# Rings of six weight buffers in the first expert layer, and another order of the first loads and steps of two graph layers

### What does this kernel compute?

```python
def _L0_ffn_ref(x, gamma, beta, Wr, br, W1, b1, W2, b2):     # E = 8 experts, K = 2, hidden 256
    xn = (x - mu) * jax.lax.rsqrt(var + EPS) * gamma + beta
    logits = jnp.einsum('bsd,de->bse', xn, Wr) + br
    top_vals, top_idx = jax.lax.top_k(logits, K)
    w = jax.nn.softmax(top_vals, axis=-1)
    ...
    for e in range(E):
        h = jax.nn.gelu(jnp.einsum('bsd,dh->bsh', xn, W1[e]) + b1[e], approximate=False)
        y_e = jnp.einsum('bsh,hd->bsd', h, W2[e]) + b2[e]
        y = y + y_e * w_full[..., e, None]

def _L1_gnn_ref(X, A, D, ...):                                # 8 heads of 16, A = D = adj
    Q, K, V = ...                                             # X @ W + b, split into heads
    scores = jnp.einsum('bhqd,bhkd->bhqk', Q, K) / jnp.sqrt(jnp.float32(D_K))
    scores = scores - dist_scale * D[:, None, :, :]
    scores = jnp.where(A[:, None, :, :] <= 0, jnp.float32(-1000000000.0), scores)
    out = jnp.einsum('bhqk,bhkd->bhqd', jax.nn.softmax(scores, axis=-1), V)
    return out.transpose(0, 2, 1, 3).reshape(b, n, H * D_K) @ W_o + b_o

def _L2_gnn_ref(x, adj, W_msg, W_upd, bias):
    h = jnp.einsum('bnf,fu->bnu', x, W_msg)
    msg_sum = jnp.einsum('bij,biu->bju', a, h)
    messages = jnp.where(deg[..., None] > 0, msg_sum / jnp.maximum(deg, 1.0)[..., None], 0.0)
    return jax.nn.relu(jnp.einsum('bnf,fu->bnu', x, W_upd) + messages + bias)

x = x + _L0_gnn_ref(_layernorm(x), adj, ...)
x = x + _L0_ffn_ref(_layernorm(x), ...)
x = x + _L1_gnn_ref(_layernorm(x), adj, adj, ...)
x = x + _L1_ffn_ref(_layernorm(x), ...)
x = x + _L2_gnn_ref(_layernorm(x), adj, ...)
...
```

### What was edited?

In the expert layer with hidden size 256 the weight rings grow from 3 to 6 buffers and the bias ring from 4 to 7; the two layers with hidden size 512 keep theirs. In head attention the load of the first group's rows comes first, then the small rows, the four weights (in the order o, k, q, v), the second group's rows and the adjacency; VectorE combines and normalises the first group ahead of the bias work, whose scratch moves from the bank `misc` to `out`; scores of the first two batches are taken before the values and the second group's transpose. In mean messages the first group's rows and adjacency are loaded ahead of the weights, and VectorE converts an adjacency behind the normalised group in place of ahead of both.

```diff
--- before.py
+++ after.py
@@ -954,7 +954,8 @@
     W = 2 * ch * P
     SLOTS, LEAD, TURN = 4, 4, 3
     ROWS = 3 if ch == 4 else 5
-    RING, BRING, XRING = 3, 4, ROWS + 1
+    RING, BRING = (3, 4) if ch == 4 else (6, 7)
+    XRING = ROWS + 1
     HI_BY_ACT = (1, 2, 3)
     DRING = 12
     seq = list(range(PAIR_TILES))
@@ -1429,16 +1430,16 @@
 
             @block.sync
             def _(sp):
-                for k in "qkvo":
-                    sp.dma_start(w[k][:], io["L1_gnn_W_" + k]).then_inc(loaded, 16)
+                fetch.load(sp, 0)
                 for n, k in enumerate("qkvo"):
                     sp.dma_start(bias_rows[n:n + 1, :], row(io["L1_gnn_b_" + k])).then_inc(loaded, 16)
                 sp.dma_start(bo_row[:], row(io["L1_gnn_b_o"])).then_inc(loaded, 16)
                 sp.dma_start(ds[:], io["L1_gnn_dist_scale"]).then_inc(loaded, 16)
+                for k in "okqv":
+                    sp.dma_start(w[k][:], io["L1_gnn_W_" + k]).then_inc(loaded, 16)
+                fetch.load(sp, 1)
                 for u in range(2):
                     sp.dma_start(adj_i[u][:], adjg[u]).then_inc(adj_in[u], 16)
-                for g in range(2):
-                    fetch.load(sp, g)
                 route.load(sp)
                 split.load(sp)
                 for g in range(2, 4):
@@ -1507,13 +1508,13 @@
                     last.then_inc(v_copied, 1)
 
                 norm.root(act, early[0])
-                act.wait_ge(prep, 4)
                 copy_xT(0)
+                act.wait_ge(prep, 2)
                 copy_k(0)
                 mask_k(0)
                 copy_q(0)
+                norm.root(act, early[1])
                 copy_v(0)
-                norm.root(act, early[1])
                 copy_xT(1)
                 exponentials(0)
                 copy_turned(0)
@@ -1586,27 +1587,27 @@
                     dve.wait_ge(masked, 2 * n + 2)
                     dve.tensor_reduce(mx[n % 2][:], sc[n % 2][:], AX_X, ALU.max, negate=True).then_inc(max_done, 1)
 
+                fetch.combine(dve, 0, norm.stats_in)
+                norm.of(dve, early[0])
+                normalise(0)
                 dve.wait_ge(prep, 1)
-                dve.tensor_copy(nds[:], misc[:, 4:5])
-                link(dve.tensor_copy(biasT[:], misc[:, 0:4]))
+                dve.tensor_copy(nds[:], out[:, 4:5])
+                link(dve.tensor_copy(biasT[:], out[:, 0:4]))
                 link(dve.tensor_scalar(nds[:], nds[:], -1.0, None, ALU.mult))
                 dve.tensor_scalar(biasq4[:], biasT[:, 0:1], DK ** -0.5, None, ALU.mult)
                 dve.wait_ge(head_made, 5)
                 dve.tensor_copy(bv_col[:], biasT[:, 2:3]).then_inc(prep, 1)
+                penalty(0)
+                fetch.combine(dve, 1, norm.stats_in)
+                mask_k(0)
+                norm.of(dve, early[1])
+                maxima(0)
+                normalise(1)
+                maxima(1)
                 dve.wait_ge(prep, 3)
                 dve.tensor_tensor(bo_wide[:], bo_row[:].unsqueeze(1).to_broadcast([1, GB, P]),
-                                  misc[0:1, 8:8 + P].unsqueeze(1).to_broadcast([1, GB, P]), ALU.add).then_inc(prep, 1)
+                                  out[0:1, 8:8 + P].unsqueeze(1).to_broadcast([1, GB, P]), ALU.add).then_inc(prep, 1)
                 route.dve_begin(dve)
-                penalty(0)
-                fetch.combine(dve, 0, norm.stats_in)
-                norm.of(dve, early[0])
-                normalise(0)
-                fetch.combine(dve, 1, norm.stats_in)
-                norm.of(dve, early[1])
-                normalise(1)
-                mask_k(0)
-                maxima(0)
-                maxima(1)
                 for g in range(groups):
                     for b in range(GB):
                         n = g * GB + b
@@ -1684,22 +1685,22 @@
                     last.then_inc(wT_ready, 1)
 
                 pe.wait_ge(loaded, 160)
-                pe.transpose(misc[:, 0:4], bias_rows[:], c.ident[0:4, 0:4])
-                pe.matmul(misc[:, 4:5], c.ones[0:1, :], ds[:], start=True, stop=True).then_inc(prep, 1)
-                pe.wait_ge(prep, 2)
-                pe.matmul(misc[0:1, 8:8 + P], bv_col[:], w["o"][:], start=True, stop=True).then_inc(prep, 1)
-                pe.wait_ge(prep, 4)
-                route.pe_begin(pe)
+                pe.transpose(out[:, 0:4], bias_rows[:], c.ident[0:4, 0:4])
+                pe.matmul(out[:, 4:5], c.ones[0:1, :], ds[:], start=True, stop=True).then_inc(prep, 1)
                 turn(0)
                 make_k(0)
+                pe.wait_ge(prep, 2)
+                pe.matmul(out[0:1, 8:8 + P], bv_col[:], w["o"][:], start=True, stop=True).then_inc(prep, 1)
                 make_q(0)
+                take_scores(0)
                 make_v(0)
+                take_scores(1)
                 pe.wait_ge(v_copied, 1)
                 turn(1)
-                take_scores(0)
-                take_scores(1)
+                route.pe_begin(pe)
                 turn_weights(0)
                 take_scores(2)
+                pe.wait_ge(prep, 4)
                 for g in range(groups):
                     for b in range(GB):
                         n = g * GB + b
@@ -1777,13 +1778,16 @@
 
             @block.sync
             def _(sp):
+                fetch.load(sp, 0)
+                sp.dma_start(adj_i[0][:], adjg[0]).then_inc(adj_in[0], 16)
+                fetch.load(sp, 1)
                 sp.dma_start(wm[:], io["L2_gnn_W_msg"]).then_inc(loaded, 16)
                 sp.dma_start(wu[:], io["L2_gnn_W_upd"]).then_inc(loaded, 16)
                 for b in range(GB):
                     sp.dma_start(bias[:, b, :], io["L2_gnn_bias"].rearrange("(o d) -> o d", o=1)).then_inc(loaded, 16)
-                for g in range(groups):
-                    if g >= 2:
-                        sp.wait_ge(adj_ready, g - 1)
+                sp.dma_start(adj_i[1][:], adjg[1]).then_inc(adj_in[1], 16)
+                for g in range(2, groups):
+                    sp.wait_ge(adj_ready, g - 1)
                     sp.dma_start(adj_i[g % 2][:], adjg[g]).then_inc(adj_in[g % 2], 16)
                     fetch.load(sp, g)
 
@@ -1808,9 +1812,9 @@
                         act.wait_ge(x_added, g - 1)
                     act.activation(up[u][:], up_bank[:].rearrange(wide, b=GB), ACT.Copy).then_inc(h_copied, 1)
 
-                act.wait_ge(ones, 2)
                 norm.root(act, norms[0])
                 copy_xT(0)
+                act.wait_ge(ones, 2)
                 copy_h(0)
                 norm.root(act, norms[1])
                 copy_xT(1)
@@ -1841,12 +1845,11 @@
                                                  ALU.subtract, ALU.mult)
                     last.then_inc(xn_ready, 1)
 
-                adjacency(0)
-                adjacency(1)
                 for g in range(2):
                     fetch.combine(dve, g, norm.stats_in)
                     norm.of(dve, norms[g])
                     normalise(g)
+                    adjacency(g)
                 for g in range(groups):
                     u = g % 2
                     if g % 2 == 0 and g + 2 < groups:
@@ -1902,8 +1905,8 @@
                         last = pe.matmul(up_bank[:, at], xT[:, at], wu[:], start=False, stop=(b == GB - 1))
                     last.then_inc(h_ready, 1)
 
+                turn(0)
                 pe.wait_ge(loaded, 96)
-                turn(0)
                 products(0)
                 turn(1)
                 for g in range(groups):
```

### What does the profiler show before the change?

The page is one execution under the profiler, slowest core; times in us unless marked ns, Lnnn a source line. Parts: engine busy times, 40 slices in busy tenths (PEclk is TensorE's granted clock), DMA queues, the critical chain, the costliest instruction groups (busy, mean ns, idle before and its releaser), DMA issues. The chain is left out here.

```text
span 4123.6 us, 49902 instructions
## 1 busy us (share of the span) xinstructions
PE 3121.9 (76%) x14500; PEld 2383.7 (58%) x14500; DVE 2527.2 (61%) x7152; ACT 1712.7 (42%) x3200; POOL 1201.9 (29%) x1153
## 2 busy tenths in 40 slices
PE   4755664888884996757888888888888866648997
PEld 4643442665663784545666666666666643336885
DVE  5864443767763785856445555554555557757888
ACT  3642332656763784112222222222222224427886
POOL 0562443012223574002112211121122112450772
PEclk7656886878986997768888888888888877768998
DMA  4213442321100774210000000000000004113774
GB/s 126 73 45 110 127 129 68 98 90 38 35 20 26 239 245 149 77 59 1 1 0 0 0 0 0 0 0 0 0 0 0 0 21 143 44 40 97 244 247 142
DMA packets 215614, 281.94 MB, mean 68 GB/s; under 512 B 64301, under 2 KB 143555, under 8 KB 215388
## 3 DMA queue, kind: packets, MB, share of 16 engines
q1 hardware_dynamic: 188124, 223.18, 18.1%
q0 software_dynamic: 27264, 56.28, 3.9%
HBM read 195.77 MB, written 83.58 MB: 68 GB/s over the span
## 5 line engine op out<-in xcount | busy, mean ns | idle before, releaser
L1087 POOL DMA_INDIRECT rows_y<-e_yrow,e_dest x468 | 517.1, 1105 | 466.7 <-DVE e_yrow L1238 351.7
L512 POOL DMA_INDIRECT rows_x<-e_rows,e_idx_a x192 | 189.5, 987 | 863.9 <-DVEq L503 812.1
L1128 ACT ACTIVATE e_g_full<-e_hid,e_bias_t 128x512 f32<-128x512 f32 x390 | 268.8, 689 | 264.5 <-PE e_hid L1303 253.2
L1226 DVE TENSOR_TENSOR e_g_lo<-e_g_full,e_g_hi 128x512 fp32r<-128x512 f32 x454 | 293.6, 686 | 6.1 <-ACT e_g_hi L1133 1.9
L1301 PE MATMUL e_hid<-e_x_hi,e_w1t 128*128 128x512 f32 x390 | 183.7, 471 | 110.8 <-issue 83.1
L1133 ACT ACTIVATE e_g_hi<-e_g_full 128x512 fp32r<-128x512 f32 x340 | 214.9, 632 | 34.0 <-PE e_ysum L1303 12.1
L2488 POOL TENSOR_TENSOR sl_sw<-sl_sw,sl_mx 128x512 f32<-128x512 f32 x72 | 72.9, 1045 | 508.6 <-DVE sl_mx L2544 508.6
L512 POOL DMA_INDIRECT rows_x<-e_rows,e_idx_b x192 | 190.7, 993 | 58.5 <-issue 57.6
L2808 PE MATMUL sl_bank<-sl_st,sl_in_t 128*128 128x256 f32 x768 | 172.3, 381 | 0.0
L1477 ACT ACTIVATE ha_sc<-ha_sc,ha_mx 128x128 f32<-128x128 f32 x512 | 156.4, 393 | 27.9 <-DVE ha_mx L1587 27.7
L1302 PE MATMUL e_hid<-e_x_lo,e_w1t 128*128 128x512 f32 x390 | 162.8, 417 | 0.0
(11 more groups left out here) (548 smaller groups left out, 8195.1 us busy)
## 6 DMA issues: line engine op xcount, KB each, us to landing
e_w1t<-e_scr SPq DMA_DIRECT2D x78, 512.0 KB, 5.2
e_w2t<-e_scr SPq DMA_DIRECT2D x78, 512.0 KB, 3.6
e_xrow<-rows_x SPq DMA_DIRECT2D x117, 260.0 KB, 4.0
e_scr<-e_cut SPq DMA_DIRECT2D x32, 512.0 KB, 3.0
e_w1t<-e_scr SPq DMA_DIRECT2D x39, 256.0 KB, 3.0
e_w2t<-e_scr SPq DMA_DIRECT2D x39, 256.0 KB
ha_fetched<-rows_y SPq DMA_DIRECT2D x16, 512.0 KB, 4.0
mm_fetched<-rows_y SPq DMA_DIRECT2D x16, 512.0 KB
```

Of the source, the lines that this page charges most:

```text
L512: pool.indirect_dma_start(c.rows_x[:], bass.IndirectOffsetOnAxis(ap=idx[:, n:n + 1], axis=0), self.xn[:, r % RROWS * GB + b, :], None, bou ...
L1087: pool.indirect_dma_start(rows_y[:], bass.IndirectOffsetOnAxis(ap=dest[:, j % DRING, k:k + 1], axis=0), yrow[j % 2][:, k, :], None, bounds ...
L1128: act.activation(g_full[k][:], hid[k][:], ACT.Gelu, bias=biases(i)[:, j:j + 1]).then_inc(gelu_done, 1)
L1226: dve.tensor_tensor(g_lo[k][:], g_full[k][:], g_hi[k][:].bitcast(F32), ALU.subtract).then_inc(lo_done[k], 1)
```

### How fast was the old version?

| what | value |
|---|---|
| median of three runs | 4130.47 us (4125.57 to 4132.18) |
| the profiled execution: time, span | 4125.51 us, 4123.6 us |
| PE, DVE, ACT, POOL busy | 76%, 61%, 42%, 29% of the span |
| mean granted clock of TensorE | 0.815 of full speed |
| first expert layer, 400 to 500 us: PE, DVE, ACT, POOL busy | 62.54, 48.79, 34.47, 50.32 us of 100 |
| the same stretch: granted clock, DMA share, GB/s | 0.81, 0.43, 130 |

### What did the forecast say?

The prediction took the ring of three to hold back rows in the first expert layer, with GpSimd the limit afterwards. Sum: 4130 - 73 - 10 - 2 = 4045 us, 8 times in 10 between 4018 and 4082 us.

### Did it help?

The edit saved 2.8% of the run time.

| | before | changed |
|---|---|---|
| median (4 runs each, same chip) | 4128.02 us | 4016.64 us |
| profiled span | 4123.6 us | 4007.9 us |

The ratio is 0.9715, with a 95% interval of 0.9699 to 0.9732: 111 us less at the medians. The forecast was 4045 us, 85 us less; the lower end of its range, 4018 to 4082 us, lies 1.4 us above the measured time.

A forecast was written before the change was run, and what follows sets the result against it.

The forecast's parts named there:

- the next limit: First expert layer: with six buffers GpSimd's scatters set the pace, about 5.4 us a tile, 40 x 5.4 = 216 us.
- the ring's wait: First expert layer: second weights wait 184.6 us in 36 tiles for output copies, holding rows back; six buffers should remove it.
- that term: First expert layer: larger rings were to take off 73 us, out of at most 86 us.
- the bound of 86 us: First expert layer: the most that could come off, from some 302 us down to 216 us.
- TensorE's slow clock: First expert layer: expected to cost some of the 86 us, so that 73 us was taken.
- Head attention: Start of head attention: rows asked for at least 4.6 us earlier, combine no longer behind bias work and router's load; 10 us.
- Mean messages: Start of mean messages: rows loaded first, worth the issue of some six small loads; 2 us.
- The strongest way to slower: First expert layer: loads crowd scatters, 1.9 us each, stage grows 54 us, time near 4172 us; chance of slower 0.03.

### Why was the prediction right in its mechanism and wrong in its size?

**The main cause: a wait in an in-order queue, paid once per tile.** Of the 115.7 us between the two profiled executions, 101.8 us come from the first expert layer; with its larger rings alone the time fell by 103 us, from 4135.0 to 4032.1 us. In this layer one queue issues all loads in program order. Before, the load of a tile's second weights waited until the output copy of the tile three back had freed the buffer, and the next tile's first weights, whose own buffer was long free, stood behind it. The timeline of the kernel before shows one turn of this loop:

```profile
404.10 0.67 ACT L1114 ACTIVATE e_yT<-e_ysum,e_bias_t 128x512 f32<-128x512 f32 x1
404.79 0.33 SPq L1056 DMA_DIRECT2D e_w2t<-e_scr  x1
...
406.96 0.33 SPq L1042 DMA_DIRECT2D e_w1t<-e_scr  x1
...
410.16 0.77 PE L1301 MATMUL e_hid<-e_x_hi,e_w1t 128*128 128x512 f32 x1 [3.42 <-issue]
...
411.81 0.69 ACT L1128 ACTIVATE e_g_full<-e_hid,e_bias_t 128x512 f32<-128x512 f32 x1 [4.79 <-PE e_hid L1303]
...
412.40 0.68 ACT L1114 ACTIVATE e_yT<-e_ysum,e_bias_t 128x512 f32<-128x512 f32 x1
...
413.11 0.33 SPq L1056 DMA_DIRECT2D e_w2t<-e_scr  x1
```

The output copy ends at 404.77 us and the queue issues the second weights (`e_w2t`) at once; 2.2 us later it comes to the first weights (`e_w1t`); 3.2 us after that TensorE begins the tile they belong to, having stood idle for 3.42 us; ScalarE does the tile's gelu, and only behind it, in its own program order, the next output copy, for which the queue is waiting again. This turn took 8.3 us from copy to copy; from the first to the last scatter the layer's 39 tiles took 301 us, 7.7 us each.

That it is this wait and not the number of buffers was shown: with three buffers kept and only the issue order changed, so that the next tile's first weights go ahead of the second weights, the time fell from 4135.0 to 4032.6 us; with one buffer more (rings of four) it fell to 4031.0 us, with three more to 4032.1 us. All three agree within the measurement (ratios 0.9749 to 0.9757, each within 0.002). Any of them puts at least one more tile between the wait and the weights that are needed. The latency is then spread over two tiles or more, 4.2 us a tile by an estimate from the 8.3 us of this turn, and GpSimd's scatters, at 5.26 us a tile, become the limit. Rings of four would have done; the fifth and sixth buffers add nothing that can be measured.

**The mechanism and the next limit: right.** The prediction said that the ring's wait holds the rows back, that it would go, and that GpSimd would then set the pace. In the changed kernel scatters follow each other with gaps of 0.30 us, and waits for rows come to 3.4 us once they have begun. From the first to the last of 156 scatters it is 204.3 us, and 203 to 205 us with the rings of six alone, the rings of four or the issue order alone. The wait itself did not go: the queue still waits 44.8 us for output copies in the changed kernel, and 67.5 us with the issue order alone changed. What went is the harm, since the weights that TensorE needs next no longer stand behind it.

**The size of that term: wrong, 73 us forecast, 101.8 us in the profile.** The prediction put the layer at 302 us before and at 40 x 5.4 = 216 us with GpSimd as the limit, and took 73 us of the 86 us between them. This is the step that failed: it missed 28.8 us, far more than any other term. Four parts, by the traces:

- 13 us were taken off the bound of 86 us for TensorE's slow clock. But GpSimd is the limit, and TensorE's clock costs nothing here as long as TensorE keeps up with it. It would have done so even at the clock of before: 62.54 us of busy time in 100 us, at 7.7 us a tile, make 4.8 us a tile, an estimate, below the 5.26 us of the scatters. And the clock did not stay there: between 400 and 500 us the granted clock rose from 0.81 to 0.95 of full speed, as these two windows show. The kernel before:

```profile
400.00:500.00 100.00, 62.54 (x240) 48.81 (x240) 48.79 (x104) 34.47 (x54) 50.32 (x50) 0.81 0.43 130
```

The changed kernel:

```profile
400.00:500.00 100.00, 77.76 (x385) 60.67 (x384) 74.78 (x163) 55.88 (x87) 76.65 (x77) 0.95 0.68 202
```

The idle stretches of 3 to 5 us ahead of first products are gone, behind which products of the kernel before ran at the lower level (0.63 us each behind the 3.42 us shown above, against 0.39 to 0.40 us at the higher level). With the issue order alone changed, the granted clock of this window is 0.97. The Trainium skill, on the page "TensorE: Matmul & The Clock Gate", in the section "What's actually happening", says that the throttled state is the default and that activity releases it; the two windows agree with it.

- 5.4 us: the sum had 40 tiles, and the kernel's description says at most 40. The trace has 156 scatters in this layer, four a tile, so 39, which is also the number in the program.
- 5.3 us: a tile needs 205.3 / 39 = 5.26 us, not 5.4 us. A scatter takes 1.01 us in the mean, where the sum had the 1.03 us of the kernel before, and most gaps are 0.30 us, where it had 0.32 us.
- 5.2 us: the wait ahead of the first scatter shrank from 48.9 to 43.7 us. It was in none of the terms, though the fifth tile had stood behind the same wait for weights. In the kernel before, its first product began after 4.93 us of idle time, at 360.20 us, and TensorE turns the first tile's output rows only behind products of the fifth, at 362.90 us.

**Head attention: 10 us forecast, 9.7 us in the profile.** The prediction had the rows asked for 4.6 us earlier and took the combine out from behind the bias work and the router's load. Before, VectorE waited for that load just ahead of the combine:

```profile
685.37 0.07 DVE L313 MEMSET filled<- 128x8 f32 x1 [4.46 <-DMA e_br_all<-in_L_ffn_br]
```

The combine now begins 5.4 us behind the phase's first load in place of 13.1 us, 7.7 us earlier. Another 6.9 us, for which the prediction named no term, come between the combine and the first scores, which are now taken ahead of the values and of the second group's transpose. So the start gains 14.6 us up to the first scores, and 12.6 us up to the first exponential. The steady part behind it, from first to last exponential, takes 552 to 563 us in the six profiles of this study (552 before, 556 in the changed kernel, 563 with the orders alone), and no run explains that spread; so the agreement of 9.7 us with 10 us is partly luck.

**Mean messages: 2 us forecast, 8.1 us measured.** The prediction priced the issue of six small loads ahead of the rows. It left out what VectorE did ahead of its combine. The kernel before:

```profile
1621.30 0.34 SPq L1780 DMA_DIRECT2D mm_wm<-in_L_gnn_W_msg  x1
...
1623.84 0.51 SPq L644 DMA_DIRECT2D mm_fetched<-rows_y  x1
...
1629.83 0.43 DVE L1834 CAST mm_adj_f<-mm_adj_i 128x512 f32<-128x512 int32 x1 [3.12 <-DMA mm_adj_i<-in_adj]
1630.17 1.13 DVE L650 SCALAR_TENSOR_TENSOR x_all<-mm_fetched,pa,x_all 128x128 f32<-128x128 f32 x4
...
1634.49 1.28 ACT L699 ACT_TABLE_LOAD   x1 [31.58 <-DVE mm_n_v L687]
```

VectorE converted both adjacencies first and waited 3.12 us for the second group's; the combine followed at once, 8.9 us behind the phase's first load, and the profile shows no wait for its rows. In the changed kernel it waits for the rows alone and begins after 4.0 us, 4.8 us earlier. ScalarE's table load of 1.28 us stood behind the group's statistics and ahead of its square root; it is now at the start of the phase, where nothing waits for it. Together this makes the first normalised group 6.2 us earlier, 15.7 us behind the first load before and 9.6 us now. Where the other 1.9 us come from is open. How much of the 4.8 us belongs to the order of the loads and how much to VectorE's own order is open too: no run separates them, nor those of head attention. With the old rings and the new orders the phase took 170.3 us as well, against 178.3 us before, and the kernel took 4115.6 us against 4135.0 us.

**The strongest way to slower did not come.** Loads that run ahead were to crowd the scatters until each took 1.9 us. The traffic in the layer rose from 129 GB/s (336 to 640 us before) to 195 GB/s (340 to 542 us in the changed kernel), and a scatter on GpSimd took 1.01 us in the mean where it had taken 1.03 us; the longest took 1.49 us in both. The Trainium skill, on the page "DMA: Bandwidth & Descriptors", in the section "Issuing engines are not separate DMA queues", says that DMAs issued by different engines run on the same 16 DMA engines and interleave; at this traffic no cost of it is seen on GpSimd.

### What carries over to other kernels?

When a queue waits long for a buffer, look at what stands behind that wait in program order: a load whose own buffer is free may be the one that the critical engine needs, and moving it ahead of the wait can be worth as much as more buffers. To size the gain, take the next limit at its own pace (a stretch where that engine runs back to back shows it), count the tiles in the trace, and take off for another engine's slow clock only if that engine's busy time a tile comes near this pace; part of the slow clock can be brought about by the very stalls that go. At the head of a phase, list what each engine does ahead of its first useful step, and which load it waits for there: here VectorE waited 4.46 us for the router's load in head attention and 3.12 us for the second group's adjacency in mean messages, and the first group needed neither for its combine.

### What was not expected of the hardware?

One scatter of 128 rows of 512 bytes occupies GpSimd for 0.97 us, with 0.30 us to the next, whether the DMA engines move 130 or 202 GB/s (400 to 500 us, before and changed); some take up to 1.49 us. TensorE's granted clock between 400 and 500 us of the same layer went from 0.81 to 0.95 with larger rings alone, and to 0.97 with another issue order alone, which leaves the work as it is and takes away stalls.
